# A fused stage between two graph attention layers: values six tiles behind the projection, or all values after all projections

## Chip, cores, metric

The kernel runs on one NeuronCore of a Trainium2 chip. The metric is device time in microseconds (us), from one launch to its end, as the median of several executions. Engines in the text: PE is TensorE, PEld its weight loads, DVE VectorE, ACT ScalarE, POOL GpSimd, SP SyncE, which here issues transfers only.

## The reference

Four graph layers on x (2048 x 512) and adj (2048 x 2048), each after a layer norm with a relu, each added to x. The change lies between the end of layer 0 and the start of layer 1:

```python
h = jnp.maximum(_layernorm(x, axis=-1), 0.0)
x = x + _L0_gnn_ref(h, adj, ...)   # its end: elu(hidden @ W_out + b_out)
h = jnp.maximum(_layernorm(x, axis=-1), 0.0)
x = x + _L1_gnn_ref(h, adj, ...)   # its start: Wh = h @ W, e_src = Wh . a1, e_dst = Wh . a2
```

`hidden` is what the first attention leaves, 16 heads of 32 columns, still to be divided by the softmax's denominators. `Wh` are the values of the second attention, 8 heads of 64 columns; the two scores of each head are eight more columns of each half of the weights.

## The kernel before, in words

The program is a row of blocks: `prepare` (adjacency, first norm, first values), `attend` for layer 0, `middle`, `attend` for layer 1, `late` and `propagate`. Between blocks every engine waits for the others. Within a block each engine runs its own list in the order in which it is written, and waits on semaphores. The change is in `middle`.

`middle` treats the 2048 tokens as NT = 16 tiles of 128 tokens. Each tile goes through two halves:

- **The projection.** POOL divides the attention's output by the denominators (L913, tiles 4 to 15). PE turns it with four transposes (`turn_o`, L927). ACT copies it from PSUM (`turned_o`, L998). PE multiplies by W_out (`product`, L935, four matmuls of 512 columns, each two rows in the trace). DVE's `exponent` adds the bias (L1056, z) and takes the minimum with 0 (L1058). ACT's `expo` takes the exponential (L1002). DVE's `residual` is three instructions: max and sum (L1063), the addition into X (L1065) and the norm's statistics (L1067). POOL adds another bias (`biased`, L906) for a copy that SP sends to DRAM.
- **The values.** For each group of four tiles DVE's `norm` turns statistics into scale and shift (L380 to L395, L432 to L435), with a square root on ACT in the middle (`root`, L1007). ACT's `normed` makes h (L1013). PE turns it (`turn_h`, L943), ACT copies it (`turned_h`, L1020), PE multiplies by the layer's weights (`value`, L954, two halves of four matmuls of 264 columns), ACT takes values and scores out of PSUM (`values`, L1025, L1026). DVE sums the turned tile over its tokens (`token_sum`, L1074). PE turns the scores into rows (`score_row`, L962), DVE copies the rows every fourth tile (`score_rows`, L1078).

DVE also quantises the third layer's weights in here, in pieces that hang on the step n: n = 6 a sum (L1084), 8 the mean taken off (L1088, L1089), 12 a variance (L1093), 14 a scaling (L1097 to L1099), 15 a clip (L1102), 16 the rounding (L1105, L1106). PE adds two small matmuls (L983, n = 8 and 12), ACT a sum of squares (L1041, n = 10) and a root (L1044, n = 14).

All engines count the same steps. In step n they handle the projection of tile n and the values of tile t = n - AHEAD:

```python
for n in range(LAST):                 # PE, L976
    t = n - AHEAD
    if n < NT:
        if n + 1 < NT:
            turn_o(n + 1)
        product(n)
    ...
    if 0 <= t + 1 < NT:
        turn_h(t + 1)
    if t >= 0:
        value(t)
```

What one tile needs of another: `product(n)` needs its own turned tile and the z of tile n - 2 (`psO` and `z` have two buffers each). `turn_o(n + 1)` needs ACT's copy of tile n, since `psT` is single. ACT's list in step n is: values of t - 1, `turned_o(n + 1)`, `root` after every fourth tile, `turned_h(t + 1)`, `expo(n)`, `normed(t + 2)`. DVE's is: `norm` after every fourth tile, `exponent(n)`, `token_sum(t)`, `residual(n)`, the weight piece.

Of the kernel before, what the change touches and what calls it, by code (L numbers as in the profile page):

```python
# [27 lines left out]
NT = N // P  # L28
# [812 lines left out]
def middle(nc, k):  # L841

    H0, H = k.heads
    AHEAD = 6
    LAST = NT + AHEAD
    WEIGHT_STEPS = 9
    with ExitStack() as ctx:
# [72 lines left out]
        def _(pe):  # L920
# [53 lines left out]
            for n in range(LAST):  # L974
                t = n - AHEAD
                if n < NT:  # L976
# [16 lines left out]
        def _(act):  # L993
# [35 lines left out]
            for n in range(LAST):  # L1029
                t = n - AHEAD  # L1030
                if t >= 1:
# [20 lines left out]
        def _(dve):  # L1052
# [64 lines left out]
            for n in range(LAST):  # L1117
                t = n - AHEAD
                if n % CH == 0 and 0 < n <= NT:
# [601 lines left out]
def program(nc, args, out):  # L1721
# [19 lines left out]
    with ExitStack() as ctx:  # L1741
# [40 lines left out]
        with ExitStack() as rows:  # L1782
            k.arow = scope(nc, rows)[0]("arow1", [HM, N], F32)
            middle(nc, k)
# [40 lines left out]
```

How the kernel before makes its waits and increments, by code:

```python
    def free(self, eng, t):  # L67
        eng.wait_ge(self.sem, t + 1)
# [1 line left out]
    def over(self, eng, t):  # L71
        eng.wait_ge(self.sem, t + 1 + self.depth)
# [8 lines left out]
    def __call__(self, ins):  # L82
        ins.then_inc(self.sem, 1)
        self.count = self.count + 1
        self.eng.wait_ge(self.sem, self.count)
# [58 lines left out]
        @block.sync  # L144
# [11 lines left out]
                sp.dma_start(w[:, :, j, 0:HD], k.w[0][:, HD * j:HD * j + HD].rearrange("(k p) n -> p k n", p=P)).then_inc(wl_in, 16)  # L156
            for t in range(CH):
                rows_in(t)
                if t:
                    tokens(t)
            for j in range(2):
                sp.dma_start(k.w1[:, :, j, 0:HD], k.w[1][:, HD * j:HD * j + HD].rearrange("(k p) n -> p k n", p=P)).then_inc(w1_in, 16)
            for i, ap in enumerate((k.s_adj, k.s_wgt, k.s_act, k.s_act2)):
                sp.dma_start(k.scal[:, i:i + 1], ap.unsqueeze(0).to_broadcast([P, 1])).then_inc(sc_in, 16)
            for t in range(NT):
                sp.wait_ge(a8_made, t + 1)
                if t + CH < NT:
                    rows_in(t + CH)
                sp.dma_start(k.a8_dram[P * t:P * (t + 1), :], a8[t % 3][:]).then_inc(a8_out[t % 3], 16)
                if t == NT - 3:
                    sp.wait_ge(g_taken, NT - CH + 1)
                    sp.dma_start(k.a_dram[0:H, 0:ROW], k.arow[0:H, 0:ROW]).then_inc(k.a_out[0], 16)
                if t == NT - 2:
                    sp.wait_ge(k.a_out[0], 16)
```

## Time and profile before

| | |
|---|---|
| median of 3 runs | 1315.89 us (1315.43 to 1318.73) |
| the profiled execution | 1316.69 us, its span 1314.9 us |
| `middle`, by PE's rows | from 493.2 us to 631.6 us of the span |
| PE over the whole span | 95% busy |
| DVE, ACT, POOL over the whole span | 72%, 65%, 7% |
| granted TensorE clock, mean | 0.987 |

The span runs from the first to the last instruction; the time of the execution also has what lies around it, 1.8 us here. Every row of a timeline begins with its start in us from the span's start, then its length in us, the engine, the line, the operation, what it writes and reads, and, in brackets, how long the engine was idle just before and what it waited for. Matmuls are pipelined, so the start of the next row is a better end for one than its length.

### The profile page before, as it was taken

To read this page: it belongs to the slowest core of one execution; us is meant where nothing else is said; L and a number is where in the kernel's file an instruction comes from. 1 tells how busy PE (TensorE), PEld (TensorE's weight loads), DVE (VectorE), ACT (ScalarE), POOL (GpSimd) and SP (SyncE) were. 2 spreads that over 40 slices of the span, in tenths; PEclk is the share of its full clock that TensorE was granted. 3 is DMA by queue.
4 is the path that set the end of the run, shared out by engine and by line. 5 is a ranking of instruction groups with operands and counts; after the bars stand their busy time and mean duration, and the time that the engine had idled before them with its cause. 6 is when DMAs were issued, how large, how long until landed. Compare 5 with 4: busy or idle time off the path is not lost. (4 is left out here: it accounts for less than half of the span.)

```text
span 1314.9 us, 42663 instructions
## 1 busy us (share of the span) xinstructions
PE 1251.5 (95%) x19500; PEld 987.1 (75%) x19500; DVE 945.3 (72%) x1296; ACT 856.6 (65%) x901; POOL 88.2 (7%) x85
## 2 busy tenths in 40 slices
PE   5997999999999999999789999999999999999998
PEld 4886999999999994667689999999444444444443
DVE  7768999999999997655788888877765684332011
ACT  4776999999999963455799988885674352000000
POOL 0000000000000004320000000000000102331000
PEclk9997999999999999999989999999999999999999
DMA  9853111101111102101111101100700000000111
GB/s 349 310 187 127 46 55 35 66 35 67 35 61 41 35 3 80 39 35 42 43 35 36 36 36 36 36 4 23 276 1 1 1 1 0 0 0 8 40 40 40
DMA packets 25850, 76.99 MB, mean 59 GB/s; under 512 B 2960, under 2 KB 5904, under 8 KB 20816
## 3 DMA queue, kind: packets, MB, share of 16 engines
q1 hardware_dynamic: 25680, 74.40, 15.9%
q8 instruction: 147, 2.41, 0.8%
q14 instruction: 23, 0.19, 0.0%
HBM read 61.61 MB, written 12.78 MB: 57 GB/s over the span
## 5 line engine op out<-in xcount | busy, mean ns | idle before, releaser
L553 ACT ACTIVATE neg<-abc,bc 128x2048 int8<-128x2048 f32 x289 | 550.9, 1991 | 2.1 <-DMA abc<-a_dram 1.2
L821 PE MATMUL att_ps<-pair,AT 128*128 128x66 f16 x4096 | 371.9, 193 | 9.6 <-DVE pair L626 6.4
L821 PEld LDWEIGHTS att_ps<-pair,AT 128*128 128x128 fp8e4 x4096 | 369.6, 98 | 10.2 <-DVE pair L626 6.5
L823 PE MATMUL att_ps<-pair,neg 128*128 128x132 f16 x4096 | 372.0, 222 | 0.0
L823 PEld LDWEIGHTS att_ps<-pair,neg 128*128 128x128 fp8e4 x4096 | 370.7, 97 | 0.0
L817 PE MATMUL att_ps<-pair,pos 128*128 128x66 f16 x4096 | 264.5, 193 | 8.8 <-DVE pair L619 3.7
L817 PEld LDWEIGHTS att_ps<-pair,pos 128*128 128x128 fp8e3 (+1 forms) x4096 | 262.3, 97 | 10.5 <-DVE pair L619 4.5
L817 PE MATMUL att_ps<-pair,neg 128*128 128x66 f16 x4096 | 264.4, 194 | 2.3 <-issue 2.3
L817 PEld LDWEIGHTS att_ps<-pair,neg 128*128 128x128 fp8e3 (+1 forms) x4096 | 262.2, 99 | 2.2 <-issue 2.2
L662 DVE TENSOR_TENSOR neg<-neg,AT 128x2048 int32<-128x2048 int32 (+1 forms) x104 | 220.5, 2121 | 6.5 <-ACT neg L553 6.1
L652 DVE TENSOR_SCALAR neg<-abc,bc 128x2048 uint8<-128x2048 f32 x95 | 120.3, 1279 | 0.0
L1620 PE MATMUL late_ps<-V,col 128*128 128x512 f16 x448 | 96.9, 379 | 1.4 <-POOL col L1592 1.4
L671 DVE TENSOR_TENSOR raw<-att_ps,rc 128x396 f32<-128x396 f32 (+1 forms) x144 | 66.7, 516 | 42.9 <-PE att_ps L817 34.4
L1620 PE MATMUL late_ps<-Y,col 128*128 128x512 f16 x448 | 96.9, 379 | 0.0
L1620 PEld LDWEIGHTS late_ps<-V,col 128*128 128x128 fp8e3 x448 | 43.8, 98 | 54.5 <-issue 1.9
L1620 PEld LDWEIGHTS late_ps<-Y,col 128*128 128x128 fp8e4 x448 | 43.9, 98 | 52.8
L1710 DVE SCALAR_TENSOR_TENSOR X<-late_ps,l_fac,X 128x512 f32 x16 | 12.0, 751 | 96.9 <-PE late_ps L1620 86.2
L665 DVE TENSOR_TENSOR pos<-neg,AT 128x2048 int32<-128x2048 int32 (+1 forms) x36 | 74.0, 2055 | 1.2
L1670 ACT ACTIVATE Y<-l_z 128x512 f32 x16 | 10.1, 632 | 94.3 <-DVE l_z L1702 94.3
L321 PE MATMUL v_ps<-w,hT 128*128 128x272 f32 x256 | 63.6, 402 | 0.0
L954 PE MATMUL h_psV<-w,h1T 128*128 128x264 f32 x256 | 60.8, 392 | 0.0
L1144 PE MATMUL late_ps<-Q,AT 128*128 128x512 bf16 x256 | 58.0, 386 | 0.4 <-PEq L1152 0.4
(240 smaller groups left out, 1453.7 us busy)
## 6 DMA issues: line engine op xcount, KB each, us to landing
abc<-a_dram SPq DMA_DIRECT2D x22, 1024.0 KB, 4.7
abc<-in_adj SPq DMA_DIRECT2D x8, 1024.0 KB, 8.9
stage<-in_adj SPq DMA_DIRECT2D x8, 1024.0 KB, 8.6
X<-in_x SPq DMA_DIRECT2D x4, 1024.0 KB, 15.0
a_dram<-a SPq DMA_DIRECT2D x16, 256.0 KB, 8.5
x_dram<-x1b SPq DMA_DIRECT2D x16, 256.0 KB, 2.0
X<-x_dram SPq DMA_DIRECT2D x4, 1024.0 KB, 10.6
S<-a_dram SPq DMA_DIRECT2D x4, 1024.0 KB, 14.5
```

Source lines behind the costliest of these rows:

```text
L321: last = pe.matmul(psV[s][:, 0:HD + H], hT[t % 3][:, f, :], w[:, f, s, :], start=(f == 0), stop=(f == KT - 1))
L553: last = act.activation(neg[:, c, :].bitcast(I8), abc[h % 2][:], ACT.Sign, bias=k.bc[:, 0, c, h:h + 1])
L652: last = dve.tensor_scalar(neg[:, c, :], abc[h % 2][:], k.bc[:, 1, c, h:h + 1], EDGE, ALU.is_lt, ALU.mult)
L662: dve.tensor_tensor(nb[:, sl], nb[:, sl], at[:, sl], ALU.bitwise_and).then_inc(cut, 1)
L665: dve.tensor_tensor(pos[:].bitcast(I32)[:, sl], nb[:, sl], at[:, sl], ALU.bitwise_xor).then_inc(pos_made, 1)
L671: dve.tensor_tensor(raw[:, ts], ps[:, (BG * h + b) % 8, 0:n * CW_].rearrange("p (t s w) -> p t s w", t=n, s=SLOTS)[:, :, :, 0:W], k.rc[:, ...
L817: last = pe.matmul(ps[:, bank, o + s * WP:o + (s + 1) * WP], m[:, c, cols].bitcast(view), pair[b][:, c, s, l, :], start=first and s == 0 a ...
L821: pe.matmul(ps[:, bank, o:o + 2 * W], k.AT8[:, c, cols].bitcast(FP8), pair[b][:, c, 0].rearrange("p l w -> p (l w)"), start=first, stop=la ...
L823: last = pe.matmul(ps[:, bank, o:o + 4 * W], neg[:, c, cols].bitcast(FP8), pair[b][:, c, 1:3].rearrange("p s l w -> p (s l w)"), start=Fal ...
L954: last = pe.matmul(psV[s][:, 0:HD + H], hT[t % 3][:, f, :], k.w1[:, f, s, :], start=(f == 0), stop=(f == KT - 1))
L1144: return pe.matmul(k.ps[:, bank, :], k.AT8[:, c, t * P:(t + 1) * P].bitcast(FP8), k.Q[:, c, :], start=(c == 0), stop=(c == NT - 1), skip_g ...
L1620: last = pe.matmul(ps[:, bank, :], col[s % 2][:, c, :].bitcast(FP8E3 if r == 1 else FP8), moving(c, m), start=(c == 0 and m == 0), stop=(c ...
```

## The change

`AHEAD` goes from 6 to NT = 16, so the loop has 32 steps instead of 22. Steps 0 to 15 hold only projections (with `turn_h(0)`, `turned_h(0)`, `normed(0)` and `normed(1)` at their end), steps 16 to 31 only values. No instruction is added or removed.

```diff
@@ def middle(nc, k):
     H0, H = k.heads
-    AHEAD = 6
+    AHEAD = NT
     LAST = NT + AHEAD
```

On PE, step 5 of the program before is followed by steps that hold both halves (L927 and L935 the projection, L943 and L954 the values, L962 a score row):

```order
 L927 MATMUL o_psT<-ident,o_0 128x128 x4
 L935 MATMUL o_psO<-wout,o0T 128x512 x4
-L943 MATMUL h_psT<-ident,h_0 128x128 x4
 L927 MATMUL o_psT<-ident,o_1 128x128 x4
 L935 MATMUL o_psO<-wout,o0T 128x512 x4
+L927 MATMUL o_psT<-ident,o_0 128x128 x4
+L935 MATMUL o_psO<-wout,o0T 128x512 x4
+L927 MATMUL o_psT<-ident,o_1 128x128 x4
+L935 MATMUL o_psO<-wout,o0T 128x512 x4
+L983 MATMUL h_psS<-wstat,ones 128x1
```

The first row with a minus is `turn_h(0)`; from there on nothing but projections follows in the changed program, up to these rows of it, where the last two products meet the first values:

```order
L927 MATMUL o_psT<-ident,o_1 128x128 x4
L935 MATMUL o_psO<-wout,o0T 128x512 x8
L943 MATMUL h_psT<-ident,h_0 128x128 x4
L943 MATMUL h_psT<-ident,h_1 128x128 x4
L954 MATMUL h_psV<-w,h1T 128x264 x8
L943 MATMUL h_psT<-ident,h_0 128x128 x4
L954 MATMUL h_psV<-w,h1T 128x264 x8
L962 MATMUL h_psA<-ident,rc 8x128
```

No product stands between two value tiles any more.

On ACT, around the same place (steps 14 to 16), the program before has between the exponential of tile 14 (the first row) and the root of the last norm group:

```order
L1002 ACTIVATE e_0<-e_0 128x512
L1013 ACTIVATE h_0<-X,nmr,rstd 128x512
L1025 ACTIVATE V<-h_psV 128x256
L1026 ACTIVATE rc<-h_psV 128x8
L1025 ACTIVATE V<-h_psV 128x256
L1026 ACTIVATE rc<-h_psV 128x8
L1020 ACTIVATE h1T<-h_psT 128x512
L1002 ACTIVATE e_1<-e_1 128x512
```

and the changed program has, from the same exponential on:

```order
L1002 ACTIVATE e_0<-e_0 128x512
L1013 ACTIVATE h_0<-X,nmr,rstd 128x512
L1020 ACTIVATE h1T<-h_psT 128x512
L1002 ACTIVATE e_1<-e_1 128x512
L1013 ACTIVATE h_1<-X,nmr,rstd 128x512
L1007 ACT_TABLE_LOAD
L1007 ACTIVATE sd<-rv 128x4
L1020 ACTIVATE h1T<-h_psT 128x512
L1013 ACTIVATE h_0<-X,nmr,rstd 128x512
```

The first h of the value half stands behind the exponential of tile 14, the second behind that of tile 15, and the copy of the second turned tile behind the root of the last norm group.

## Rows read from the trace of the kernel before

**Rows 1.** Busy time per engine in the middle of the stage; last three: clock, DMA, GB/s
```profile
526.00:588.00 62.00, 62.00 (x264) 42.67 (x263) 38.93 (x77) 33.86 (x73) 18.60 (x15) 1.00 0.09 35
```
**Rows 2.** Timeline of PE, the first six products and the row after them
```profile
496.39 3.60 PE L935 MATMUL o_psO<-wout,o0T 128*128 128x512 f32 x8
...
515.75 3.60 PE L935 MATMUL o_psO<-wout,o0T 128*128 128x512 f32 x8
521.91 0.66 PE L943 MATMUL h_psT<-ident,h 128*128 128x128 f32 x4 [2.56 <-ACT h L1013]
```
**Rows 3.** Timeline of PE, the start of one step with both halves and of the next
```profile
530.38 0.60 PE L927 MATMUL o_psT<-ident,o 128*128 128x128 f32 x4
...
538.37 0.60 PE L927 MATMUL o_psT<-ident,o 128*128 128x128 f32 x4
```
**Rows 4.** Timeline of PE, the end of the stage, values alone
```profile
606.37 0.27 PE L962 MATMUL h_psA<-ident,rc 128*8 128x128 f32 x1
608.88 1.09 PE L943 MATMUL h_psT<-ident,h 128*128 128x128 f32 x4 [2.24 <-ACT h L1013]
609.76 5.01 PE L954 MATMUL h_psV<-w,h1T 128*128 128x264 f32 x16
...
614.72 0.60 PE L943 MATMUL h_psT<-ident,h 128*128 128x128 f32 x4
...
627.04 3.73 PE L954 MATMUL h_psV<-w,h1T 128*128 128x264 f32 x16
```
**Rows 5.** Timeline of DVE, projections alone: z of tiles 3, 4 and 6, and what belongs to them
```profile
508.71 1.29 DVE L1058 TENSOR_SCALAR e<-z 128x512 f32<-128x512 f32 x1
...
512.76 0.67 DVE L1056 TENSOR_TENSOR z<-o_psO,bout 128x512 f32<-128x512 f32 x1
...
519.33 0.69 DVE L1056 TENSOR_TENSOR z<-o_psO,bout 128x512 f32<-128x512 f32 x1
520.06 0.43 DVE L1058 TENSOR_SCALAR e<-z 128x512 f32<-128x512 f32 x1
521.18 0.69 DVE L1063 SCALAR_TENSOR_TENSOR z<-z,e 128x512 f32<-128x512 f32 x1 [0.70 <-ACT e L1002]
...
527.20 0.67 DVE L1056 TENSOR_TENSOR z<-o_psO,bout 128x512 f32<-128x512 f32 x1
```
**Rows 6.** Timeline of DVE, the pieces of the weights' quantisation
```profile
531.10 2.27 DVE L1084 TENSOR_REDUCE wstat<-abc 128x1 f32<-128x2048 f32 x1
...
547.87 1.47 DVE L1089 TENSOR_SCALAR abc<-abc,wstat 128x2048 f32<-128x2048 f32 x1
...
597.26 0.15 DVE L1097 RECIPROCAL wstat<-wstat 128x1 f32<-128x1 f32 x1
...
599.14 0.68 DVE L1078 COPY arow<-h_psA 8x512 f32<-8x512 f32 x1
...
603.64 2.20 DVE L1102 TENSOR_SCALAR abc<-abc 128x2048 f32<-128x2048 f32 x1
```
**Rows 7.** Timeline of ACT: exponential and first h; the last root and what follows
```profile
520.52 0.63 ACT L1002 ACTIVATE e<-e 128x512 f32<-128x512 f32 x1 [1.47 <-DVE e L1058]
521.05 0.80 ACT L1013 ACTIVATE h<-X,nmr,rstd 128x512 f32<-128x512 f32 x1
...
606.49 0.21 ACT L1007 ACTIVATE sd<-rv 128x4 f32<-128x4 f32 x1 [2.27 <-DVE rv L383]
606.61 0.58 ACT L1020 ACTIVATE h1T<-h_psT 128x512 f32<-128x512 f32 x1
```
**Rows 8.** Groups by line in the stage, and POOL's timeline: busy us, mean ns
```profile
L906 POOL TENSOR_TENSOR x1b<-X,b 128x512 f32<-128x512 f32 x16 | 21.3, 1331 | 43.8 <-DVE X L1065 43.8
...
508.67 1.05 POOL L913 TENSOR_TENSOR o<-V,den 128x512 f32<-128x512 f32 x1
```
**Rows 9.** Windows of 3 us, columns as in rows 1 (the clock third from the end)
```profile
519.00:522.00 3.00, 0.44 (x2) 0.09 (x2) 2.17 (x6) 1.53 (x4) 0.00 (x0) 1.00 0.01 4
...
609.00:612.00 3.00, 3.00 (x10) 2.48 (x11) 2.93 (x4) 1.80 (x6) 0.00 (x0) 0.50 0.00 0
```

## The prediction

> **What bounds the kernel now.** I read first the busy time of the engines in windows of the stage, then PE's timeline for its gaps, then DVE's and ACT's timelines for what ended each gap. In the middle of the stage PE is busy for all of 62 us, while DVE has 38.9 and ACT 33.9 [rows 1]: there PE sets the pace. A step with both halves takes 538.37 - 530.38 = 7.99 us [rows 3]. It is the sum of its parts: six products start at 496.39 to 515.75, so a projection costs 19.36 / 5 = 3.87 [rows 2], and three value tiles take 627.04 - 614.72 = 12.32, or 4.11 each [rows 4]. PE stands still for more than a moment only twice: 2.56 us for the first h [rows 2], and 2.24 us for the h behind the last norm group, after which the next tile takes 614.72 - 608.88 = 5.84 instead of 4.11 at the low clock, 1.73 more [rows 4]. The reader is to see one thing besides: these 22 steps work because each step gives DVE 8 us for work of about 4.
>
> **What the change moves.** PE's instructions stay the same, 16 x 3.87 + 16 x 4.11, so nothing is gained in work; only waits can differ. Up to the z of tile 4 at 519.33 both programs do the same. From there a projection is followed by a projection, and the question is whether DVE can serve one every 3.87 us.
>
> Step A, **DVE's interval from z to z**. Projections alone stand in the trace: z of tile 4 at 519.33, of tile 6 at 527.20 [rows 5], so 7.87 / 2 = 3.93 us a tile. The chain is short of buffers, not of arithmetic: z, minimum, a wait of 0.70 for ACT's exponential, then from 521.18 three instructions, and only then the next z. 3.93 is over PE's 3.87 before anything is added. DVE bounds every step of the first phase, and each further instruction on it is paid in full:
> - a norm group: z of tile 3 to z of tile 4 is 519.33 - 512.76 = 6.57 [rows 5], so it adds 2.64. Two of them lie between tile 4 and tile 15: 5.3.
> - the weights' sum (n = 6): 2.27 and an issue gap, 2.3 [rows 6].
> - the mean taken off (n = 8): 1.47 in rows 6, where POOL's work waited for it; here the same length of work (L1089 and L1102 have 2048 elements) meets POOL's x1b, which L1102 met with 2.20. I take 1.75 and 0.2 for L1088: 1.95, ends 1.65 and 2.4.
> - the variance (n = 12): 0.2, as the small L1097.
> - the scaling (n = 14): from 597.26 to 599.14, 1.9 [rows 6].
>
> From z of tile 4 to z of tile 15 there are 11 intervals: 11 x 3.93 = 43.2, and 5.3 + 2.3 + 1.95 + 0.2 + 1.9 = 11.65. So z(15) comes at 519.33 + 54.8 = 574.2.
>
> PE is not late for this: ACT's copy of tile n + 2 follows the exponential of tile n, 1.19 us after z(n) (520.52 - 519.33), by 0.53; with the copy of 0.6 and the transposes of 0.5 product(n + 2) starts at z(n) + 2.85 and is through 3.6 later, at z(n) + 6.45. z(n + 2) is due at z(n) + 7.86. This slack of 1.4 us is what a slower PE could use up in the first phase. ACT's square (n = 10) and root (n = 14) fit between two exponentials; if not, they cost up to 1 us together. POOL has 1.33 for x1b and 1.05 to 1.3 for o per tile [rows 8], under 3.93. SP only sends.
>
> Step B, **a race between DVE and POOL**. The minimum (L1058) takes 0.43 us, but 1.29 where POOL's o began at 508.67, 0.04 before it [rows 5, 8]: DVE waited until POOL was through. Of the four such meetings in the first phase of the trace one was lost. In the changed program tiles 10 and 11 meet so again (after a norm group or a weight piece POOL is long done, and after tile 15 there is no o): 2 x 0.86 x 1/4 = 0.4, ends 0 and 1.7. z(15) is then at 574.6. The Trainium skill (SBUF — State Buffer, Who interferes with whom) says that the port pair of DVE and GpSimd is an exclusive lock on which the loser blocks fully; the row agrees, 1.29 against 0.43. If every operation of DVE under one of POOL's blocked, an estimate by that page would be 0.86 for all eleven tiles, 9.5; but the row at 520.06 with 0.43 shows that it takes a tie.
>
> Step C, **the seam**. turn_h(1) waits for the second h, which stands on ACT behind the exponential of tile 15. That begins 1.19 after z(15), h 0.53 later, it takes 0.80, and PE follows by 0.06 (521.05 + 0.80 to 521.91 [rows 2, 7]): z(15) + 2.6 = 577.2. PE was through with the last product about 570.7 and with turn_h(0) soon after, so it waits some 5 us, and value(0) stands behind this wait. turn_h(2) waits for the third h, behind root(3) and the second copy. DVE: residual at z + 1.85, clip at + 3.93 (the place of a next z), from the clip to the root 606.49 - 603.64 = 2.85 [rows 6, 7], copy 0.12 later, h 0.49 after it, 0.80 and 0.06: z(15) + 8.25 = 582.85. PE itself, from turn_h(1): 4.0 for transposes and value(0) without a score row, 581.2; at the low clock 5.75, 582.95. After over 5 us of waiting I expect the low clock, as after 2.24 us in rows 4. Both ways meet at 582.9, so here the clock is nearly free.
>
> Step D, **the values**. From turn_h(2) to value(15) there are 14 tiles at 4.11: 57.5, so value(15) starts at 640.4. Before, it starts at 627.04 [rows 4]. What follows it is the same, and all engines meet at the end of the block, so the next stage absorbs nothing. For a low clock that lasts into the next tile I add 0.4 (ends 0 and 1.7). Sum: 13.4 + 0.4 = **13.8 us**.
>
> Against the profiled execution of 1316.69 this gives 1330.5. It lies 0.8 above the median of the runs, so for a median 1329.7; I say 1330.
>
> **The two waits that go.** Before, 2.56 + 2.24 + 1.73 = 6.5 us of PE were lost; they are all inside the 627.04 that I compare with. By PE's work alone value(15) would start at 496.39 + 16 x 3.87 + 0.5 + 4.0 + 57.5 = 620.3. So the changed program loses 20 us where 6.5 were lost.
>
> **Rivals.**
> 1. *The clock falls in the first phase too.* PE will have gaps of 2.2 to 2.5 us before products 9, 10 and 14. For it: 1.73 lost after 2.24 us [rows 4]. Against: after 2.56 us at 519 the clock stayed high [rows 2, 9], and the slack of 1.4 leaves 0.3 of each fall. Several falls, one longer at the seam, and lost races give 1330.5 + 3 x 0.3 + 1.7 + 1.3 = 1334.4. The Trainium skill (TensorE: Matmul & The Clock Gate, Loop structure matters more than you think) holds that long waits between groups of matmuls leave them cold and back-to-back ones keep them warm; it speaks against the seam and the first phase. The trace agrees at 609 (0.50 in rows 9) and not at 519 (1.00).
> 2. *PE stays the bound, the kernel gets faster.* If norm and weights hid beside the longer run of products, only the seam would be left: 620.3 and, by rows 2 and 4, two waits of some 2.4, so 625.1, 1.9 earlier than before: 1314.8; with the clock high throughout and no waits, 6.7 earlier, 1310.0. It decides at the point where DVE's interval, additions included, falls under 3.87. The trace has 3.93 bare and (43.2 + 11.65) / 11 = 4.99 with them. For it speaks only PE's full window in rows 1, where each step holds values too.
> 3. *Another stage gives it back*, or the slower stage changes the clock of the next one, and the sum comes out within 4 us of before: 1316 to 1320. All engines meet between blocks, so I see no way but luck.
>
> **How the numbers follow.** My forecast has 0.78, rival 1 0.15, rival 2 0.04, rival 3 0.03. A change of this kernel is told from none at 0.3%, about 4 us. Forecast and rival 1 are slower. Rival 2 gives 0.02 to faster and 0.02 to same, rival 3 its 0.03 to same; 0.01 goes from the forecast to faster for what I don't see: faster 0.03, same 0.05, slower 0.92. The range: downwards the additions can be less by about 1 (no lost race, clip unblocked) in each of A, B and C, and PE's chain can catch up a little, 5 to 6 in all: 1324. Upwards rival 1 and its lost races, 1334.4, and 1.5 for ACT's extra pieces: 1336.
>
> **What would show it.** In the changed profile: PE with 3.9 to 5 us from product to product, not 3.87; each z directly behind the residual before it, with no wait for o_psO on DVE after tile 4; the minimum at 1.29 in one or two places; ACT's second h about 2.6 after z(15), near 577; turn_h(2) near 583; then 4.11 a tile and value(15) near 640. A z that waits for PE in the first phase would make step A wrong; turn_h(1) that comes before the exponential of tile 15, step C; a tile of values at other than 4.11 or low clock beyond the first, step D.

## The result, and the profile after

The changed kernel takes 1330.28 us (median of 4 runs, 1329.11 to 1333.98), the kernel before 1317.31 (4 runs); the ratio is 1.0100, with a 95% interval of 1.0083 to 1.0117. The kernel is 13 us slower. The profiled execution of the changed kernel is its longest, 1333.98 us, with a span of 1332.2.

In that trace I read the same three timelines as before the change. First DVE, z of tiles 4, 6, 9, 12, 14 and 15, and two of the places that the sum spoke of:

```profile
521.03 0.69 DVE L1056 TENSOR_TENSOR z<-o_psO,bout 128x512 f32<-128x512 f32 x1
...
529.28 0.69 DVE L1056 TENSOR_TENSOR z<-o_psO,bout 128x512 f32<-128x512 f32 x1 [0.29 <-PE o_psO L935]
530.00 1.08 DVE L1058 TENSOR_SCALAR e<-z 128x512 f32<-128x512 f32 x1
...
546.64 1.67 DVE L1089 TENSOR_SCALAR abc<-abc,wstat 128x2048 f32<-128x2048 f32 x1
548.35 0.69 DVE L1056 TENSOR_TENSOR z<-o_psO,bout 128x512 f32<-128x512 f32 x1
...
562.51 0.69 DVE L1056 TENSOR_TENSOR z<-o_psO,bout 128x512 f32<-128x512 f32 x1
...
570.74 0.69 DVE L1056 TENSOR_TENSOR z<-o_psO,bout 128x512 f32<-128x512 f32 x1 [0.16 <-PE o_psO L935]
...
576.53 0.69 DVE L1056 TENSOR_TENSOR z<-o_psO,bout 128x512 f32<-128x512 f32 x1
```

From z(4) to z(15) are 576.53 - 521.03 = 55.5 us, 5.05 a tile. In the same trace DVE's waits say why it is DVE and not PE. The two rows give, for what DVE waited for, the us in total, how often, and the longest: the exponential in every one of the 16 tiles, PE's product in three (3.2 us of its 3.6 is the first product of all).

```profile
DVE z L1063 <- ACT e L1002: 11.1, 16, 0.7
DVE z L1056 <- PE o_psO L935: 3.6, 3, 3.2
```

Then PE's timeline, the gaps of the first phase, the seam, and the ends of the row of values:

```profile
523.48 0.63 PE L927 MATMUL o_psT<-ident,o 128*128 128x128 f32 x4 [2.43 <-ACT o0T L998]
523.95 5.29 PE L935 MATMUL o_psO<-wout,o0T 128*128 128x512 f32 x8
...
545.00 0.63 PE L927 MATMUL o_psT<-ident,o 128*128 128x128 f32 x4 [2.46 <-ACT o0T L998]
545.46 3.60 PE L935 MATMUL o_psO<-wout,o0T 128*128 128x512 f32 x8
...
564.95 1.04 PE L927 MATMUL o_psT<-ident,o 128*128 128x128 f32 x4 [2.16 <-ACT o0T L998]
565.79 8.35 PE L935 MATMUL o_psO<-wout,o0T 128*128 128x512 f32 x16
...
573.98 0.60 PE L943 MATMUL h_psT<-ident,h 128*128 128x128 f32 x4
579.11 1.12 PE L943 MATMUL h_psT<-ident,h 128*128 128x128 f32 x4 [4.53 <-ACT h L1013]
580.02 4.76 PE L954 MATMUL h_psV<-w,h1T 128*128 128x264 f32 x16
584.75 0.66 PE L943 MATMUL h_psT<-ident,h 128*128 128x128 f32 x4
...
642.34 3.73 PE L954 MATMUL h_psV<-w,h1T 128*128 128x264 f32 x16
```

The gaps end with ACT's copy, as the chain says. The product at 523.95 ran at the low clock (granted 0.51 from 524 to 527), and so did part of the two products from 565.79 on (0.50 from 565 to 568). The seam is one wait of 4.53 us. The turn at 584.75 follows without a wait because value(0) ran at the low clock (0.50 from 579 to 582). On ACT the second h stands where it was expected, behind the exponential of tile 15, and the third behind the root of the last group:

```profile
577.72 0.63 ACT L1002 ACTIVATE e<-e 128x512 f32<-128x512 f32 x1 [2.51 <-DVE e L1058]
578.26 0.80 ACT L1013 ACTIVATE h<-X,nmr,rstd 128x512 f32<-128x512 f32 x1
...
583.31 0.20 ACT L1007 ACTIVATE sd<-rv 128x4 f32<-128x4 f32 x1 [2.95 <-DVE rv L383]
583.42 0.58 ACT L1020 ACTIVATE h1T<-h_psT 128x512 f32<-128x512 f32 x1
583.90 0.80 ACT L1013 ACTIVATE h<-X,nmr,rstd 128x512 f32<-128x512 f32 x1
```

That third h was through at 584.70, so PE's own work and the chain over ACT end together there.

Where the span's 17.3 us come from: z(0) itself is 1.7 later (501.82 against 500.12). It is no part of the change: the instructions up to it are the same, and seven of the twelve kernels below start late by 1.2 to 1.8 us like this one and five do not. From z(0) to value(15) there are 140.5 us, before 126.9: 13.6, the change. The rest, 2.0, lies behind the stage, in stages whose instructions are unchanged; it was not followed further. So 13.6 is the number to hold against the prediction's 13.8, and the medians differ by 13.0.

### The profile page after: what moved, and what is told of

Read it like the earlier page. It is cut to its first block and busy times, and to the rows that moved or that the text cites. A ratio compares the mean times of both kernels' runs of the same rounds, so it can differ in the third digit from the quotient of the medians.

```text
span 1332.2 us, 42652 instructions
## 1 busy us (share of the span) xinstructions
PE 1258.4 (94%) x19489; PEld 990.6 (74%) x19500; DVE 947.2 (71%) x1296; ACT 856.5 (64%) x901; POOL 88.6 (7%) x85
## 5 line engine op out<-in xcount | busy, mean ns | idle before, releaser
L954 PE MATMUL h_psV<-w,h1T 128*128 128x264 f32 x256 | 60.6, 391 | 0.0
L935 PE MATMUL o_psO<-wout,o0T 128*128 128x512 f32 x128 | 60.4, 618 | 0.0
```

The lines of the kernel that those rows point to most:

```text
L935: last = pe.matmul(psO[t % 2][:], oT[t % 2][:, f, :], w[:, f, :], start=(f == 0), stop=(f == KT - 1))
L954: last = pe.matmul(psV[s][:, 0:HD + H], hT[t % 3][:, f, :], k.w1[:, f, s, :], start=(f == 0), stop=(f == KT - 1))
```

## The experiments

Twelve kernels were run. The stage is compared by the time from z(0) to value(15) in each profile, which leaves the 1.7 us of the start out; before it is 126.9, after 140.5. Each profile is one execution, and a fall of the clock in it costs 1.7 to 2.4 us where nothing covers it. Differences between kernels are those of their medians where the text names neither the stage nor the ratio.

**The weights' pieces out of the first phase** (AHEAD = NT; their places in PE's and ACT's lists move with them):

```diff
-            weight = {6: weight_sum, 8: weight_centred, 12: weight_variance, 14: weight_scaled, 15: weight_clipped, 16: weight_rounded}
+            weight = {16: weight_sum, 18: weight_centred, 22: weight_variance, 24: weight_scaled, 25: weight_clipped, 26: weight_rounded}
```

> The changed program with the weights' pieces moved to steps 16 to 26, where DVE idles. My theory (in the first phase every instruction on DVE is paid in full): z of tile 15 comes 2.3 + 1.85 + 0.2 + 1.9 = 6.3 us earlier, the clip leaves the seam too, and the time falls by 6.3 to 8 us, to 1323 +- 1.5. Rival, the interval is set by the round trip over PE and ACT, and the pieces hide in it: a fall of under 2 us.

1323.71 us, ratio to before 1.0048 (1.0031 to 1.0066), 6.6 less than the changed kernel; the stage 133.4, so 7.1 less. z(15) comes 68.9 after z(0) instead of 74.7, so 5.8 earlier; expected were 6.3, and by the rows of the changed kernel the four pieces took 6.05 (2.17, 1.87, 0.15 and 1.86). The pieces were paid nearly in full, as the theory has it, and the rival is out. The other 1.3 us come behind z(15), where the clip no longer stands ahead of the last norm group.

**The residual behind the next z**, and the norm group and its root one place later:

```diff
-                if n % CH == 0 and 0 < n <= NT:
-                    norm(n // CH - 1)
...
                 if n < NT:
                     exponent(n)
...
-                if n < NT:
-                    residual(n)
+                if 0 < n <= NT:
+                    residual(n - 1)
+                if n % CH == 0 and 0 < n <= NT:
+                    norm(n // CH - 1)
```

> The changed program with the residual of tile n - 1 issued behind the z of tile n, and the norm group behind that, so that DVE does not wait 0.70 us for ACT's exponential in each tile. My theory (3.93 a tile is DVE's work of 3.2 and this wait): z to z falls to PE's 3.87 where nothing is added, additions hide in part, the first phase is 7 to 8 us shorter, 1322.5 +- 2. Rival, DVE's work alone is the bound: no wait for the exponential left on DVE and yet under 2 us gained.

1325.67 us, ratio 1.0058 (1.0041 to 1.0074), 4.6 less; the stage 136.3, 4.2 less. Both forecasts missed: the theory had 7 to 8 us less in the first phase, where z(0) to z(15) lost 5.2 (69.5 instead of 74.7), and the rival under 2. The wait for the exponential is gone from DVE's list and a third of the gain did not come. Here are two tiles of DVE and what POOL did beside them:

```profile
547.00 0.67 DVE L1056 TENSOR_TENSOR z<-o_psO,bout 128x512 f32<-128x512 f32 x1
547.71 0.43 DVE L1058 TENSOR_SCALAR e<-z 128x512 f32<-128x512 f32 x1
548.05 1.54 DVE L1063 SCALAR_TENSOR_TENSOR z<-z,e 128x512 f32<-128x512 f32 x1
...
550.97 0.67 DVE L1056 TENSOR_TENSOR z<-o_psO,bout 128x512 f32<-128x512 f32 x1
```
```profile
547.73 1.31 POOL L913 TENSOR_TENSOR o<-V,den 128x512 f32<-128x512 f32 x1
550.46 1.27 POOL L906 TENSOR_TENSOR x1b<-X,b 128x512 f32<-128x512 f32 x1 [1.42 <-DVE X L1065]
```

z to z is 3.97 again. DVE's L1063, two tensors in and one out, has 1.54 instead of 0.69: it begins at 548.05, while POOL's o runs until 549.04. In the changed kernel POOL's o falls just into the 0.70 us in which DVE waits for ACT, and L1063 behind it has 0.76 at most. That wait was not free time; it was shared. POOL is not all of it: z(14), which in the changed kernel waits 0.16 for its product, waits 1.73 here, behind products at the low clock (granted 0.75 from 560 to 563 and 0.68 from 563 to 566):

```profile
566.33 0.69 DVE L1056 TENSOR_TENSOR z<-o_psO,bout 128x512 f32<-128x512 f32 x1 [1.73 <-PE o_psO L935]
```

**POOL idle in the first phase**, on top of the residual's move:

```diff
-        DIVIDED = k.scaled[0]
+        DIVIDED = NT
...
+            pool.wait_ge(x_made, NT)
             for t in range(DIVIDED, NT):
```

> The run with the residual behind the next z, and POOL without work in the first phase: its division of tiles 4 to 15 by the softmax's denominators is left out for 15 of 16 heads (the last head's is done by DVE for all tiles, some 0.5 us more ahead of the stage), and its x1b of all tiles comes in the second phase. This leaves part of the computation out. My theory (the lock with POOL took what the residual's move should have gained: L1063 at 1.53 instead of 0.69 four times, L1058 at 1.31 once): no DVE operation over its bare length, 3 to 5 us less than the run with the residual alone, 1321.5. Rival, PE's round trip through ACT's copies set that interval: under 1.5 us less.

1318.50 us, ratio 1.0006 (0.9994 to 1.0019), 7.2 less than with the residual's move alone; expected were 3 to 5. z(0) to z(15) is 63.6 against 69.5. DVE's rows by line, first with POOL, then without:

```profile
L1063 DVE SCALAR_TENSOR_TENSOR z<-z,e 128x512 f32<-128x512 f32 x16 | 14.3, 896 | 0.0
L1058 DVE TENSOR_SCALAR e<-z 128x512 f32<-128x512 f32 x16 | 8.5, 533 | 0.5
```
```profile
L1064 DVE SCALAR_TENSOR_TENSOR z<-z,e 128x512 f32<-128x512 f32 x16 | 11.0, 685 | 0.0
L1059 DVE TENSOR_SCALAR e<-z 128x512 f32<-128x512 f32 x16 | 6.8, 427 | 0.5
```

In these two lines DVE is busy 5.0 us less (the lines are one further down). This is not yet the account of the 5.9 us. Some of the longer minima stood where DVE would have waited for PE all the same. And without POOL the clock is high through the whole first phase (1.00 from 515 to 563), and the wait of 1.73 for a product at the low clock is gone. An estimate of what POOL took from DVE directly is 5.9 - 1.7 = 4.2, which is in the 3 to 5 expected; the 1.7 came with it in this pair of profiles, and that POOL caused the fall is not shown. POOL's small share of the kernel, 7%, hid this.

**The seam.** First only the h of tile 1 ahead of the exponential of tile 15, then also the last norm group at step 18:

```diff
+                if t + 2 == 1:
+                    normed(t + 2)
                 if n < NT:
                     expo(n)
-                if 0 <= t + 2 < NT:
+                if 0 <= t + 2 < NT and t + 2 != 1:
                     normed(t + 2)
```

> The changed program with only the h of tile 1 moved ahead of the exponential of tile 15 on ACT. PE's wait of 4.5 us before the second turn goes. My theory (behind it turn_h(2) waits for the last norm group at the same point): the wait comes back before turn_h(2), gain 0 to 1 us, 1330. Rival, the seam costs this wait: a gain of 4 us or more, 1326.

1329.92 us, ratio 1.0093 (1.0077 to 1.011): no gain. PE's timeline has the wait in its new place:

```profile
575.80 0.65 PE L943 MATMUL h_psT<-ident,h 128*128 128x128 f32 x4 [1.39 <-ACT h L1013]
576.30 3.73 PE L954 MATMUL h_psV<-w,h1T 128*128 128x264 f32 x16
584.59 1.12 PE L943 MATMUL h_psT<-ident,h 128*128 128x128 f32 x4 [4.56 <-ACT h L1013]
```

4.53 us became 1.39 and 4.56, and turn_h(2) starts 8.2 us after z(15), as before the edit. The low clock now falls on value(1), where nothing covers it: from turn to turn 6.6 us instead of 4.2, so this profile's stage is even longer, 142.9.

```diff
-                if n % CH == 0 and 0 < n <= NT:
+                if n in (4, 8, 12, 18):
-                    norm(n // CH - 1)
+                    norm(min(n // CH - 1, NC - 1))
```

> As the run before, and the last norm group (DVE and ACT) two steps later, where nobody waits for it yet. My theory: both waits of the seam go, the values start right behind the last product, value(15) near 636 instead of 642.3, gain 5 to 6.5 us, 1324.5. Rival, the values' first tiles are held by something else (ACT's copies behind the exponential): gain under 2.

1325.44 us, ratio 1.0054 (1.0037 to 1.0071), 4.8 less; the stage 136.0, 4.5 less, and value(15) at 637.85 instead of 642.34. The expectation had 636 and a gain of 5 to 6.5; the 1.39 us for h(1) stayed, since it stands behind ACT's copy of the first turned tile. Both waits had to go together: two chains end at one place.

**Eleven projections ahead.**

> AHEAD = 11, so that eleven steps hold projections alone. My theory: up to product 11 PE loses 9.3 us to DVE (one norm group, the weights' sum and the mean, 6.9 us of it) where the program before loses 2.6; the seam does not exist, since products stand between the first values: + 6.8 us, 1324. Rival, most of the 13 us is the seam: + 2 us or less.

1322.38 us, ratio 1.0035 (1.002 to 1.005), so 4.6 more than before by the ratio and 5.5 by the medians; the stage 132.5, 5.6 more. Fewer than the 6.8 expected. With no seam at all, this much stays: the seam is not most of the loss, and DVE's interval is. The 1.2 us that are missing from the expectation lie at the end of the stage. Up to turn_h(1), with its five more products at 3.87 taken off, PE is 7.9 us later than before (turn_h(1) comes 53.55 after z(0) instead of 26.27), and two products at the low clock (521.96 and 543.63) are in that. Behind it the program gains 2.3: before, PE waits 2.24 and then has a tile at the low clock, 1.73; here it waits 1.97 for a score row and the clock stays high.

**All three edits at AHEAD = NT.**

> The changed program with all three edits: the weights' pieces at steps 16 to 26, the residual behind the next z, the last norm group at step 18 and the h of tile 1 ahead of the exponential of tile 15. My theory (the loss of two phases is DVE's chain and the seam, nothing else): z(0) to value(15) falls from 140.5 us to 123 to 126, the time to 1316 +- 2, about that of the program before and not clearly below it. Rival, two phases cost something of their own: 1321 or more.

1316.60 us, ratio 0.9998 (0.9989 to 1.0008): with these three out, two phases are as fast as the kernel before as it was given. The stage has 128.9, not 123 to 126: the max and sum (here L1065) stands at a mean of 936 ns in this profile, POOL again, and z(14) waits 1.91 for a product at the low clock. That two phases cost nothing is not shown by this, since the edits help the alternating program as well: a run below has the residual's move and clip and rounding later at AHEAD = 7 and takes 1311.28, with a stage of 122.1. So two phases were still 5.3 us behind it.

**The program before, with clip and rounding two steps later** (`17: weight_clipped, 18: weight_rounded`):

> The program before (AHEAD = 6) with only the clip and the rounding of the weights moved from steps 15 and 16 to 17 and 18, behind the last norm group. My theory: the h behind that group is 2.24 us earlier, PE's wait of 2.24 us goes and with it the tile at the low clock (1.73): - 3 to - 4 us, 1313.5. Rival, another chain ends at the same place, or the clock falls all the same: - 2 us or less.

1314.49 us, ratio 0.9977 (0.9966 to 0.9988), 3.0 less by the ratio and 2.4 by the medians, between theory and rival. The wait of 2.24 us [rows 4] is 0.56, and the tile behind it runs at the high clock:

```profile
610.39 0.66 PE L943 MATMUL h_psT<-ident,h 128*128 128x128 f32 x4 [0.56 <-ACT h L1013]
610.88 3.73 PE L954 MATMUL h_psV<-w,h1T 128*128 128x264 f32 x16
```

The move of clip and rounding alone did not do this. In this profile the clock fell near the start of the stage, behind the wait for the first h, where it had stayed high before [rows 2]:

```profile
523.42 0.66 PE L943 MATMUL h_psT<-ident,h 128*128 128x128 f32 x4 [2.55 <-ACT h L1013]
...
524.45 5.29 PE L935 MATMUL o_psO<-wout,o0T 128*128 128x512 f32 x8
```

From there on PE is 1.68 us later than before, up to the turn of the h behind the last norm group, which stands 108.75 after z(0) instead of 108.76: the same place. z(15) comes 1.67 later, so the move took 1.68 us out of the chain from z(15) to this h, PE's own lateness hid the same amount, and 0.56 stayed. The stage is 1.7 shorter because it has its one low clock at the start and not there.

**One and two more steps ahead.** AHEAD = 7 with this move; AHEAD = 7 with this move and the residual's; AHEAD = 7 alone; AHEAD = 8 with the weights' move:

> AHEAD = 7 with clip and rounding at steps 17 and 18, the residual where it was. Expected: PE waits 2.4 us for ACT's copy of tile 6 in place of the first h, and no longer behind the last norm group (there is a step more in between): 1314 +- 1.5. Rival: one more projection alone costs another DVE interval, 1316.

> AHEAD = 7, clip and rounding at steps 17 and 18, and the residual behind the next z. Products and values alternate from step 6 on, so DVE has 8 us a step. Expected: PE's wait for the first h falls from 2.56 to about 1.3 and the one behind the last norm group goes: 1313 +- 1.5, the fastest. Rival: the first wait stays at 2.5 whoever it waits for, and the time is that of the program with the weights moved alone, 1314.5.

> AHEAD = 7 and nothing else. The run with AHEAD = 7 and the clip and rounding moved came out at 1310.4, 4 us under the same move at AHEAD = 6, where I had expected the same. Theory: one step more between the projection and the values takes the wait behind the last norm group by itself, whatever the weights do: 1311 to 1312, no wait of 2.24 us for the h behind it. Rival: the move of the weights gives this too, and AHEAD = 7 alone keeps a wait there: 1314 or more.

> AHEAD = 8 with clip and rounding at steps 17 and 18. Theory: up to step 7 DVE has only the weights' sum (2.3 us) in the way, and the slack between product and z hides it, so 1311 +- 1. Rival, each projection without values beside it costs its share of DVE's excess (13 us over ten steps, 1.3 each): 1312 or more.

| | median us | ratio to before, interval | z(0) to value(15) |
|---|---|---|---|
| AHEAD 7, weights moved | 1310.44 | 0.9952 (0.9936 to 0.9969) | 124.5 |
| AHEAD 7, weights and residual moved | 1311.28 | 0.9957 (0.9941 to 0.9974) | 122.1 |
| AHEAD 7 alone | 1316.94 | 0.9995 (0.9982 to 1.0008) | 126.1 |
| AHEAD 8, weights moved | 1313.50 | 0.9973 (0.9961 to 0.9985) | 125.2 |
| AHEAD 6, weights moved | 1314.49 | 0.9977 (0.9966 to 0.9988) | 125.3 |

The theory that AHEAD = 7 takes the last wait by itself fell: 1316.94, where it had 1311 to 1312. The h is no longer late there, but DVE's copy of a score row stands behind the clip and the norm group, and PE waits for that:

```profile
605.24 0.27 PE L962 MATMUL h_psA<-ident,rc 128*8 128x128 f32 x1 [1.96 <-DVE arow L1078]
```

With the weights moved this wait is 0.28. So step and weights work together, but this shows 1.7 us in the stage of the 6.5 between the two medians. The first two kernels of the table beat both given ones, by about 6 us against the kernel before. Which of the two is faster can't be told: their intervals overlap, and most of the 2.4 us between their stages is one product at the low clock (granted 0.60 from 524 to 527), which the second does not have. Both came out below what was expected (1314 and 1313, each +- 1.5), though their waits came as expected: 2.42 us for ACT's copy with the weights moved, 1.34 with the residual moved too. Why 4 us lie between AHEAD 7 and AHEAD 6 with the weights moved is open. The stage shows 0.8 of it, and the profile of AHEAD 7 can't show more: it is of the longest of its 4 runs, 1314.64, and the other three have 1309.70 to 1310.74. AHEAD = 8 missed its 1311 by 2.5 us and came out as its rival had it, 1312 or more: in its trace PE waits 1.06 us for an h at 538.06, the second of the value half, as at the seam.

## Why the prediction came out, point by point

- **Step A, DVE's interval: held, within 0.3 us.** z(4) to z(15) was forecast at 54.85 and 0.4 for races and is 55.5. The norm groups added 2.6 and 2.4, the mean 1.87 (forecast 1.95), the scaling 1.86. That the weights' pieces are paid for is shown by the run with the weights late; for the norm groups the trace's intervals alone say it. The sum is closer than its terms, which is in part luck: the norm groups came 0.3 lower, waits for PE (next point) and the race 0.7 higher. Its remark that a step gives DVE 8 us for work of about 4 is low: by rows 1 it is 38.93 / 62 x 7.99 = 5.0 with the additions.
- **A detail of step A missed.** I expected no wait of DVE for PE after tile 4, and had called one a sign against step A; there were two, 0.29 and 0.16. They leave the step standing, at 0.45 of 55.5 us. Both follow a product at the low clock (5.29 instead of 3.60 at 523.95). This is the mechanism of rival 1, and its price was right for the first: 1.7 us, of which the slack of 1.4 leaves 0.3. So rival 1 took place in part. It cost 0.45 directly and probably the race of the next point too.
- **Step B, the race: the size held, the place missed.** One minimum was lengthened, by 0.65 us, at tile 6; I had named tiles 10 and 11. At tile 6 of the kernel before POOL's o waits for PE, and I had not seen that this wait goes. Nor was it a tie: z(6) was 0.29 late for the product at the low clock, POOL's o began at 529.76 and the minimum at 530.00. An estimate without that lateness is 529.71, ahead of POOL, as in the ties of tiles 5, 10 and 11, which DVE won. The run with the weights late has the same pair at tile 6, a wait of 0.30 and a minimum of 1.09. So that 0.65 lies near the forecast 0.4 is luck.
- **Step B, the bound on it, missed more.** I took the lock with POOL for a matter of ties on the minimum, and read this from the row at 520.06, which does not show it: behind a norm group POOL was idle there (its o had ended at 518.49). The run with the residual's move shows that it reaches L1063 as well, and that the 0.70 us wait was its cover. The sum was not hurt, because the changed kernel keeps that wait.
- **Step C, the seam: held.** turn_h(1) came 2.58 after z(15) (forecast 2.6), turn_h(2) 8.22 (forecast 8.25), and the low clock was free there, 5.64 from turn to turn with no second wait. The run with the h of tile 1 moved shows it: value(0) ran at the high clock, and turn_h(2) came at the same place. The two seam runs show that both chains end there.
- **Step D: held.** 642.34 - 584.75 = 57.6 for 14 tiles, forecast 57.5. The 0.4 for a longer low clock was not needed.
- **Rival 2 is refuted** by DVE's wait rows above and by the run with the weights late; rival 3 by the 13.0 us between the medians: what arrives at the end of the stage, 13.6, is not given back. A cost of 2.0 behind the stage in the profiled execution stays unexplained.

## What to carry to other kernels

A step that alternates two kinds of work gives the engine beside the bound twice the time for its share. Before such work is sorted into phases, add up that engine's interval in one phase alone, waits and side work included: here 3.93 us against PE's 3.87 looked like a draw, and the 11.65 us of side work decided it. An edit that repairs the phases is to be tried on the alternating loop too, before phases are called free. Small jobs hung on a step number (a norm group, a weight's quantisation) belong where the helper engine idles, and where two chains end at one wait, take both or neither.

## What had not been expected of the hardware

POOL's division holds back a DVE operation with two SBUF tensors as inputs (L1063) just as it does the minimum with one: 1.54 us instead of 0.69, 0.43 becoming 1.29. It works both ways: the division has 1.05 us where it begins first and 1.31 where it begins 0.02 behind DVE's minimum. L1056, which reads PSUM and one SBUF tensor, kept 0.67 to 0.69 in every row shown, also where POOL's x1b ran beside it. POOL, at 7% of the span, cost some 4 us in the first phase with the residual's move, where DVE set the pace, and nearly 6 with the clock fall that went with it.

PE's granted clock fell after waits of 2.43 and 2.16 us (products at 523.95 and 565.79 at the low clock) and not after one of 2.46 in the same phase (545.46, 3.60 us); in the run with the h of tile 1 moved it fell after that one too (545.43, 5.16 us). The wait for the first h was 2.56 us in the kernel before and left the clock high, and 2.55 us in the kernel with clip and rounding later, where the product behind it had 5.29 us. The length of the wait alone did not tell.
